# A graph attention kernel whose second attention is rearranged: one ratio per row, later evictions, and normalisation on VectorE

### What does this kernel compute?

```python
def gnn0(x, adj):                       # first layer, 4 heads of 64
    q, k, v = heads(x @ Wq.T + bq), heads(x @ Wk.T + bk), heads(x @ Wv.T + bv)
    scores = clip(q @ k.T / sqrt(64), -10, 10)
    scores = where(adj == 0, -10, scores)
    out = concat(softmax(scores) @ v) @ Wo.T + bo + x
    return layernorm(out) * gamma + beta
def gnn1(h, adj):                       # second layer: the second attention
    q = heads(h @ W)
    e = leaky_relu(q @ a_src [:, None] + q @ a_dst [None, :], 0.2)
    e = where(adj > 0, e, -9e15)
    return elu(concat(softmax(e, axis=keys) @ q))
x = layernorm(x + gnn0(x, adj))         # x: (8, 2048, 256) f32, adj: (2048, 2048) int32
x = layernorm(x + gnn1(x, adj))
```

### What does the change do?

Each attention row keeps its softmax when numerator and row sum are divided by one number. Before, the two sides of a row were scaled by exp(s - m) and exp(0.2 s - m); now the negative side alone is scaled, by the ratio exp(-0.8 max(s, 0)), and the positive side is added unscaled, in two half-size steps for each bank. The evictions are issued after unit 2 of the next head in place of unit 0. The sum of the values over all key tiles, used for rows without an edge, is taken by halving adds in place of one reduction, and is applied to the positive side alone (65 in place of 130 columns). The upper half of the scaled values is copied into a packed bf16 tile; TensorE read it before from the fp32 tile at a stride. The last normalisation is one VectorE instruction per token tile; before, it was one ScalarE instruction per tile. The steps that finish a batch, the exponentials of ScalarE and the output stores stand at other units.

```diff
--- before.py
+++ after.py
...
-                                           (TARGET, exponents[:, 0], 1.0, 0.0),
-                                           (TARGET + 1, exponents[:, 1], 1.0, 0.0)):
+                                           (RATIO, above[:], SLOPE - 1.0, 0.0)):
...
-            nc.vector.tensor_scalar(small[:], total[:], SLOPE, None, ALU.mult).then_inc(dve_step, 1)
-            dve.wait_ge(dve_step, 2)
-            nc.vector.tensor_tensor(largest[:], total[:], small[:], ALU.max).then_inc(dve_step, 1)
-            dve.wait_ge(dve_step, 3)
-            nc.vector.tensor_tensor(exponents[:, 0], total[:], largest[:], ALU.subtract)
-            nc.vector.tensor_tensor(exponents[:, 1], small[:], largest[:], ALU.subtract).then_inc(exponents_ready, 1)
+            nc.vector.tensor_scalar(above[:], total[:], 0.0, None, ALU.max).then_inc(exponents_ready, 1)
...
+    EVICT_AT = G_RING - 2
...
-    PREP_STEPS = 5
+    LEVELS = NT.bit_length() - 1
+    PREP_STEPS = 5 + LEVELS
...
-        product = [sb(f"product{i}", [P, 2, NT, DV], F32) for i in range(2)]
+        product = sb("product", [P, 2, NT, DV], F32)
+        high = [sb(f"high{i}", [P, 2, NT, DV], BF16) for i in range(2)]
...
-        total = sb("total", [P, DV], F32)
-        total_high = [sb(f"total_high{i}", [P, 2, DV], BF16) for i in range(2)]
-        total_low = [sb(f"total_low{i}", [P, 2, DV], F16) for i in range(2)]
+        total = sb("total", [P, TH, DV], F32)
+        total_high = [sb(f"total_high{i}", [P, DV], BF16) for i in range(2)]
+        total_low = [sb(f"total_low{i}", [P, DV], F16) for i in range(2)]
...
-        scaled = [sb(f"scaled{i}", [P, NT, 2, DV], F32) for i in range(2)]
+        sums = [sb(f"sums{i}", [P, NT, DV], F32) for i in range(2)]
...
                         load_head(b, h + 1)
-                    if h == H - 1 and not first:
+                    if h == 2 and not first:
                         for k in range(2):
...
-                high = product[i][:].bitcast(BF16)[:, :, :, 1::2]
...
                         for side in range(2):
-                            for part in (high, low[i]):
+                            for part in (high[i], low[i]):
                                 mm = nc.tensor.matmul(to[:, side * DV:(side + 1) * DV], matrices[side][:, j2, cols],
...
-                        for part, sums in enumerate((total_high, total_low)):
-                            mm = nc.tensor.matmul(to, c.no_edge[:, cols].bitcast(F8), sums[i][:].rearrange("p s d -> p (s d)"),
+                        for part, totals in enumerate((total_high, total_low)):
+                            mm = nc.tensor.matmul(to[:, 0:DV], c.no_edge[:, cols].bitcast(F8), totals[i][:],
...
-        EXP_AFTER = (UNITS - 2, UNITS - 1)
+        EXP_AFTER = (UNITS, UNITS + 2)
...
-            def norm(b, k, t):
-                if t == 0:
-                    act.wait_ge(shift_ready, 2 + 2 * b + k + 1)
-                mm = nc.scalar.activation(work[k][:, t, :], x1[k][:, t, :], ACT.Identity,
-                                          bias=shift[k][:, t:t + 1], scale=rstd[k][:, t:t + 1])
-                if t == TH - 1:
-                    mm.then_inc(normed, 1)
-
...
-                        if h == H - 1 and not first:
-                            t = PAIR * q + j2
-                            norm(b - 1, t // TH, t % TH)
...
                 factor = factors[h][:, side, :].unsqueeze(2).to_broadcast([P, NT, DV])
-                nc.vector.tensor_tensor(product[i][:, side], values[i][:], factor, ALU.mult).then_inc(prep_step, 1)
+                if side == 0 and not (isinstance(head, int) and head == 0):
+                    dve.wait_ge(prep_step, PREP_STEPS * (head - 1) + 4)
+                nc.vector.tensor_tensor(product[:, side], values[i][:], factor, ALU.mult).then_inc(prep_step, 1)
+
+            def take_high(b, h):
+                dve.wait_ge(prep_step, PREP_STEPS * (H * b + h) + 2)
+                nc.vector.tensor_copy(high[h % 2][:], product[:]).then_inc(prep_step, 1)
 
             def take_low(b, h):
-                i = h % 2
-                dve.wait_ge(prep_step, PREP_STEPS * (H * b + h) + 2)
-                nc.vector.tensor_tensor(low[i][:], product[i][:], product[i][:].bitcast(BF16)[:, :, :, 1::2],
-                                        ALU.subtract).then_inc(prep_step, 1)
-
-            def add_values(b, h):
-                i = h % 2
-                nc.vector.tensor_reduce(total[:], values[i][:].rearrange("p t d -> p d t"), AXIS_FREE, ALU.add
+                dve.wait_ge(prep_step, PREP_STEPS * (H * b + h) + 3)
+                nc.vector.tensor_tensor(low[h % 2][:], product[:], high[h % 2][:], ALU.subtract
                                         ).then_inc(prep_step, 1)
+
+            def add_values(b, h, level):
+                width = TH >> level
+                if level == 0:
+                    pairs = values[h % 2][:, 0:width, :], values[h % 2][:, width:2 * width, :]
+                else:
+                    dve.wait_ge(prep_step, PREP_STEPS * (H * b + h) + 4 + level)
+                    pairs = total[:, 0:width, :], total[:, width:2 * width, :]
+                nc.vector.tensor_tensor(total[:, 0:width, :], *pairs, ALU.add).then_inc(prep_step, 1)
 
...
                 i = h % 2
-                both = total[:].unsqueeze(1).to_broadcast([P, 2, DV])
-                dve.wait_ge(prep_step, PREP_STEPS * head + 4 + part)
+                dve.wait_ge(prep_step, PREP_STEPS * head + 4 + LEVELS + part)
                 if part == 0:
-                    nc.vector.tensor_copy(total_high[i][:], both).then_inc(prep_step, 1)
+                    nc.vector.tensor_copy(total_high[i][:], total[:, 0, :]).then_inc(prep_step, 1)
                 else:
-                    nc.vector.tensor_tensor(total_low[i][:], both, total_high[i][:], ALU.subtract
+                    nc.vector.tensor_tensor(total_low[i][:], total[:, 0, :], total_high[i][:], ALU.subtract
                                             ).then_inc(split_ready, 1)
 
-            def evict(b, h, k):
+            def scale_bank(b, h, k):
                 head = H * b + h
...
                 count = tiles.stop - tiles.start
-                factor = factors[h][:, TARGET:TARGET + 2, tiles].rearrange("p s t -> p t s")
-                nc.vector.tensor_tensor(scaled[i][:, tiles], acc[(BANKS * h + k) % PSUM_BANKS][:, 0:count],
-                                        factor.unsqueeze(3).to_broadcast([P, count, 2, DV]), ALU.mult
-                                        ).then_inc(banks_evicted, 1)
-
-            def add_sums(b, h):
+                factor = factors[h][:, RATIO, tiles].unsqueeze(2).to_broadcast([P, count, DV])
+                nc.vector.tensor_tensor(sums[i][:, tiles], acc[(BANKS * h + k) % PSUM_BANKS][:, 0:count, 1], factor,
+                                        ALU.mult).then_inc(negatives_scaled, 1)
+
+            def add_bank(b, h, k):
                 i = h % 2
-                dve.wait_ge(banks_evicted, PSUM_BANKS + BANKS * (H * b + h + 1))
-                nc.vector.tensor_tensor(scaled[i][:, :, 0], scaled[i][:, :, 0], scaled[i][:, :, 1], ALU.add
-                                        ).then_inc(group_added, 1)
+                dve.wait_ge(negatives_scaled, BANKS * (H * b + h) + k + 1)
+                tiles = bank_tiles(k)
+                nc.vector.tensor_tensor(sums[i][:, tiles],
+                                        acc[(BANKS * h + k) % PSUM_BANKS][:, 0:tiles.stop - tiles.start, 0],
+                                        sums[i][:, tiles], ALU.add).then_inc(banks_evicted, 1)
 
...
                 head = H * b + h
-                dve.wait_ge(group_added, head + 1)
+                dve.wait_ge(banks_evicted, PSUM_BANKS + BANKS * (head + 1))
                 if not (isinstance(head, int) and head == 0):
                     dve.wait_ge(group_ready, head)
-                nc.vector.reciprocal(inverse[:], scaled[h % 2][:, :, 0, DH]).then_inc(inverse_ready, 1)
+                nc.vector.reciprocal(inverse[:], sums[h % 2][:, :, DH]).then_inc(inverse_ready, 1)
 
...
                 dve.wait_ge(inverse_ready, H * b + h + 1)
-                nc.vector.tensor_tensor(hidden[:, :, h * DH:(h + 1) * DH], scaled[h % 2][:, :, 0, 0:DH],
+                nc.vector.tensor_tensor(hidden[:, :, h * DH:(h + 1) * DH], sums[h % 2][:, :, 0:DH],
                                         inverse[:].unsqueeze(2).to_broadcast([P, NT, DH]), ALU.mult
...
                 hold(dve, stats_ready, 2 * b + k + 1, held)
-                hold(dve, shift_ready, 2 * b + k + 1, held)
+                hold(dve, normed, 2 * b + k + 1, held)
                 for t in range(TH):
...
 
-            def take_shift(b, k):
-                dve.wait_ge(rstd_ready, 2 * b + k + 1)
-                dve.wait_ge(normed, 2 * b + k + 1)
-                nc.vector.scalar_tensor_tensor(out=shift[k][:], in0=moments[k][:, :, 0], scalar=-1.0, in1=rstd[k][:],
```

(89 more changed lines are left out.)

### What does the profiler show before the change?

The page is one execution under the profiler, slowest core; times in us unless marked ns, Lnnn a source line. Parts: engine busy times, 40 slices in busy tenths (PEclk is TensorE's granted clock), DMA queues, the critical chain, the costliest instruction groups (busy, mean ns, idle before and its releaser), DMA issues. The chain is left out here.

```text
span 4478.7 us, 151198 instructions
## 1 busy us (share of the span) xinstructions
PE 3800.9 (85%) x64084; PEld 3042.8 (68%) x64084; DVE 3934.2 (88%) x4261; ACT 2778.0 (62%) x3290; POOL 2344.2 (52%) x1014
## 2 busy tenths in 40 slices
PE   8889788888888888888888876667599889898986
PEld 4555566666666666666666655556499889898986
DVE  5666799999999999999999988999589889888986
ACT  3333466666666666666666652222498888888885
POOL 1111598999999999999999994444000000000000
PEclk9999899999999999999999997888799999999998
DMA  6776322121221221211212204444311221222111
GB/s 215 227 230 218 83 56 47 43 57 32 57 57 33 57 49 41 56 41 48 57 32 57 56 11 145 138 144 133 130 53 42 85 85 59 71 77 85 59 68 59
DMA packets 296722, 368.77 MB, mean 82 GB/s; under 512 B 89952, under 2 KB 257248, under 8 KB 290016
## 3 DMA queue, kind: packets, MB, share of 16 engines
q1 hardware_dynamic: 296160, 359.78, 27.0%
HBM read 222.63 MB, written 137.10 MB: 80 GB/s over the span
## 5 line engine op out<-in xcount | busy, mean ns | idle before, releaser
L645 ACT ACTIVATE attend_probs<-attend_probs,const_exp_bias 128x1024 f32<-128x1024 f32 x1024 | 1178.1, 1151 | 631.3 <-DVE attend_probs L678 626.2
L678 DVE SCALAR_TENSOR_TENSOR attend_probs<-attend_s_ps,layer_clip_mask 128x1024 f32<-128x1024 f32 x1024 | 1207.7, 1206 | 101.0 <-PE attend_s_ps L594 100.4
L1410 PE MATMUL attend_acc<-attend_product,attend_positive 128*128 128x65 bf16 x8192 | 1079.9, 195 | 97.0 <-DVE attend_negative L1495 78.7
L1410 PE MATMUL attend_acc<-attend_low,attend_positive 128*128 128x65 f16 x8192 | 1079.2, 195 | 32.9 <-issue 32.9
L1410 PE MATMUL attend_acc<-attend_product,attend_negative 128*128 128x65 bf16 x8192 | 1080.2, 195 | 5.0 <-issue 5.0
L1410 PE MATMUL attend_acc<-attend_low,attend_negative 128*128 128x65 f16 x8192 | 1080.5, 195 | 1.6 <-issue 1.5
L1442 ACT ACTIVATE attend_sign<-attend_src_row,attend_factors 128x2048 int8<-128x2048 f32 x512 | 989.3, 1990 | 131.2 <-DVE attend_positive L1490 116.1
L594 PE MATMUL attend_s_ps<-attend_q_high,attend_k_split 128*128 128x512 f16 x2048 | 801.2, 391 | 274.3 <-DVE attend_probs L678 206.7
L688 DVE TENSOR_TENSOR attend_rest<-attend_probs 128x1024 f16<-128x1024 f32 x512 | 946.3, 1848 | 0.0
L1410 PEld LDWEIGHTS attend_acc<-attend_product,attend_positive 128*128 128x128 fp8e4 x8192 | 803.9, 98 | 105.4 <-issue 103.5
L1410 PEld LDWEIGHTS attend_acc<-attend_low,attend_positive 128*128 128x128 fp8e4 x8192 | 799.1, 98 | 34.7 <-issue 34.7
(11 more groups left out here) (121 smaller groups left out, 7125.7 us busy)
## 6 DMA issues: line engine op xcount, KB each, us to landing
attend_src_row<-src_rows SPq DMA_DIRECT2D x32, 1024.0 KB, 4.9
v_split<-project_v_out SPq DMA_DIRECT2D x32, 520.0 KB, 3.0
v_whole<-project_v_sum SPq DMA_DIRECT2D x32, 520.0 KB, 4.7
attend_values<-v_split SPq DMA_DIRECT2D x32, 520.0 KB, 6.9
attend_whole<-v_whole SPq DMA_DIRECT2D x32, 520.0 KB, 8.5
v_ones<-finish_v SPq DMA_DIRECT2D x16, 1040.0 KB, 7.3
attend_values<-v_ones SPq DMA_DIRECT2D x32, 520.0 KB, 3.4
project_x_in<-in_x SPq DMA_DIRECT2D x32, 512.0 KB, 5.8
```

The lines of the kernel that those rows point to most:

```text
L645: nc.scalar.activation(probs[u % P_RING][:], probs[u % P_RING][:], ACT.Exp, bias=c.exp_bias[:], scale=SCALE).then_inc(probs_ready, 1)
L678: nc.vector.scalar_tensor_tensor(out=probs[u % P_RING][:], in0=s_ps[u % S_RING][:], scalar=-RAW_CLIP, in1=c.clip_mask[:, KT * j:KT * (j + ...
L1410: mm = nc.tensor.matmul(to[:, side * DV:(side + 1) * DV], matrices[side][:, j2, cols], part[:, side, j, :], start=first, stop=False, skip_ ...
```

### How fast was the old version?

| what | value |
|---|---|
| time, median of 3 runs | 4479.65 us (4476.94 to 4481.85) |
| the profiled execution: time, span | 4480.75 us, 4478.7 us |
| busy: PE, DVE, ACT | 85%, 88%, 62% of the span |
| mean granted TensorE clock | 0.944 |
| busy from 3240 to 4480 us: PE, DVE, ACT | 1095.49, 1075.06, 1042.02 of 1240 us |

### Faster or slower?

New time over old: 1.0174, so slower.

The changed kernel takes 4556.77 us (median of 4 runs, 4551.6 to 4561.67) against 4478.3 us: ratio 1.0174, 95% interval 1.0156 to 1.0191. The profiled execution took 4555.06 us.

A forecast was written before the change was run, and what follows sets the result against it. VectorE was taken to bound the middle heads, with VectorE and TensorE taking turns in the second attention; 5 us a batch won around the loop head less 2 given back, over some seven batches, about 20 us: 4460 us, range 4420 to 4500.

The forecast's parts named there:

- VectorE runs further ahead before it evicts: Two heads around the second attention's loop head: one of several reasons for taking 5 us a batch there; no own size.
- the strongest way to the other side: Second attention: TensorE waits about 3 us for a free bank at each head, time about 4495 us; slower overall 0.26.
- the forecast gain: Second attention: 5 us a batch won around the loop head, 2 given back; 3 us over some seven batches, about 20 us.
- The slow clock behind the stalls: Second attention: a slow clock follows TensorE's wait of about 3 us for a bank at each head; no own size.
- the narrower no-edge products: Two heads around the loop head: no-edge products half as wide, one reason for the 5 us a batch; no own size.
- The middle heads stay at about 73 to 77 us: Two heads in a batch's middle, 73.2 us before: VectorE gains 2 to 7 us of work a batch, hardly longer.
- Win 5 us a batch in the other two heads: Two heads around the loop head, 82.2 us before, where VectorE waits for TensorE: 5 us a batch taken as won.
- The strongest rival: Theory of the experiments: VectorE got more work and became slower as a whole; the prediction gives it no chance.
- the prediction's sum of VectorE's work: Second attention: about 2.0 us a head saved, packed copy 1.2 to 2.3 us and normalisation 5 us a batch added.
- the halving sum: VectorE, per head: the reduction of 2.04 us becomes a halving sum of 975 elements, about 1.3 us.

### Why was the prediction wrong?

The main cause: the change puts the bank evictions after unit 2 of the next head, behind VectorE instructions that cannot run before TensorE has ended the old head. TensorE then stands for a free bank, 110.4 us in the second attention (0.8 us before). With the evictions alone one unit earlier, after unit 1, the changed kernel took 4480.9 us in place of 4556.8, and TensorE waited 4.2 us for evictions.

- The prediction forecast 4460 us, about 20 us faster, with a range up to 4500 us. The kernel became 78 us slower. Later evictions were counted as a gain ("VectorE runs further ahead before it evicts"). This is the step that failed. VectorE may not run past the fourth unit ahead, so ahead of an eviction after unit 2 it meets the wait for the old head's end, and what it issues from that end to the first eviction is time that TensorE stands still, once the two free banks are filled. One unit later than unit 0 was a gain (4513.0 us with evictions after unit 0, 4480.9 after unit 1); two were not.
- The stall was seen, as the strongest way to the other side, at about 3 us per head and 4495 us. The mechanism was right, and so, nearly, was the total: 3 us at each of 32 heads is 96 us, and 110.4 us were measured in 24 stalls. The price does not follow from it: 96 us on top of 4460 us is 4556 us, not 4495, and the measured time was 4556.8 us. That this sum hits so closely is in part luck, since other waits fell by 34 us and the forecast gain was not there in that form. Single stalls were 2.8 to 2.9 us in the first batch and 4.6 us on average, up to 7.2 us, because steps of the batch before stand there too (a 2.28 us add, or the statistics). Moving the scaling multiplications alone behind the late evictions gave 44 us back (4512.3 us), about half of it as TensorE's idle time and half as its busy time.
- The slow clock behind the stalls was named without a price. From 3240 us on the mean granted clock fell from 0.97 to 0.91, yet TensorE's busy time stayed (1095.5 and 1094.3 us), so that the whole loss is idle time (143.2 to 219.0 us). What offsets the slow clock is that the change makes the matmuls faster, which the prediction left without a number: it names the narrower no-edge products (for rows without an edge) and counts the packed upper half of the scaled values only as work for VectorE. With 3240 to 4400 us cut into stretches of 2 us, those in which TensorE was busy throughout at clock 1.00 hold 34.3 matmuls per us before and 35.9 after. For some 33250 matmuls that is about 45 us, an estimate from these two paces. In stretches without a no-edge product the paces were 35.3 and 36.0; that the packing does this part is not shown by a run of its own.
- "The middle heads stay at about 73 to 77 us": VectorE was busy 76.4 us in them (69.5 before), as sized: sixteen normalisations at about 0.32 us each when issued back to back, and packed copies at 1.18 us. But the heads took 87.0 us, 13.8 more. TensorE stood idle 9.5 us more there: within these heads 9.6 us for evictions (12.3 us of waits ended there, less the 4.1 us that lay ahead of them, and 1.4 us of the stall at their end; none before) and 4.6 us beside the transfers (0.3 before; the stores and loads had come into these heads, forecast as harmless), against 4.3 us less for matrices. For as many matmuls it was busy 4.3 us longer, at a mean granted clock of 0.89 (1.00 before). The 9.5 and the 4.3 us make up the 13.8.
- "Win 5 us a batch in the other two heads": 82.2 us became 77.8 us, 4.4 us, the forecast size in that batch. The reasons given were not tried one by one. TensorE was busy 68.95 us there, 3.5 us less than before, so most of it can be the faster matmuls. The rest of the change is a gain once the two costs are out: with evictions after unit 1 and the normalisation with its stores as before, the kernel took 4462.6 us, ratio 0.9964 (0.9951 to 0.9976) to the kernel before. In its profiled execution TensorE was busy 33 us less than before (1062.4 us from 3240 us on) and idle 14 us more.
- The strongest rival, that VectorE simply had too much work, falls as the main cause: with all the added work in place, evictions after unit 1 made the kernel as fast as before (ratio 1.0009, 0.9998 to 1.002). Putting the normalisation back on ScalarE, with the stores and loads at their old place, gave 24 us with the bank waits unchanged (112.9 us), and 18 us with evictions after unit 1. One size in the prediction's sum of VectorE's work was off without effect: the halving sum took 1.6 us a head (its four widths have means of 691, 429, 286 and 228 ns) in place of 1.3.
- The late evictions are not the same cost in every kernel: put alone into the kernel before, they cost 34 us, with 90.7 us of bank waits, 74 us less of other waits and 16 us more of busy time. There the scaling multiplication comes behind the evictions.

Open: whether the 24 us belong to VectorE's normalisation or to the place of the transfers, since one run moved both; and why evictions after unit 0, the old place, give the changed kernel only 4513.0 us. There TensorE's waits for matrices were 104.2 us, against 50.3 us in the kernel before. Of these, 41 us are one wait of 5.8 us in each of seven batches, where the change puts four long VectorE steps behind one unit (8.1 us together); before, they stood at four units, and no wait for a matrix passed 3.7 us. The same wait is there with evictions after unit 1, and nearly all that is left of matrix waits when the normalisation is back as well (41 of 42.0 us). That spreading the four steps out would win it was not tried.

### What carries over to other kernels?

When a step that frees a buffer is moved later in an in-order engine, list what stands between the last wait for the engine that needs the buffer and that step: that sum, less what the engine can still do with the buffers that are free, is the stall, and it comes at every round. Its price is its length times the number of rounds (here 3 us at 32 heads, 96 us). Of the three places tried in this kernel the best was just ahead of the first instruction that must wait for the end of the old round (unit 1: 4480.9 us; unit 0: 4513.0; unit 2: 4556.8), neither the earliest nor the latest.

### What did the runs show of the hardware?

A stall can cost more than its length. After the 5.1 us stall that ended at 3739.4 us the granted clock stood at 0.50, 1.2 of 2.4 GHz, until 3744 us: 85 matmuls in 4.64 us of work, where the pace ahead of the stall gives 270 / 8 x 4.64 = 157. Behind each of the 14 stalls of 5.0 to 7.2 us the granted clock was 0.50 over the next 2 us; behind the ten shorter ones (1.2 to 3.4 us) it was between 0.50 and 1.00. By the Trainium skill, "TensorE: Matmul & The Clock Gate", section "What's actually happening", the gate passes either half or all of the clock by how busy the engine has been; the 0.50 and 1.00 here agree.

The packed copy of 2080 elements from fp32 to bf16 took 1180 ns, half of the subtraction of the same size (2319 ns). The Trainium skill, "VectorE: DVE Perf Modes", section "Mode 2×_2P — use both read ports for one tensor", says that an instruction with a single source in SBUF can read through both ports, which one with two tensors cannot; the two durations agree. The normalisation also has a single tensor source, and took 407 ns for 256 elements, close to the 429 ns of a two-tensor add of 260; no doubled pace shows there.
